# The prologue's shifted rows in full rows of 4 KB, multiplied tile by tile and not split

## What was changed

The prologue's shifted rows are loaded in 15 transfers of whole rows (1,024 columns, 4 KB) in place of 30 of half rows, with a semaphore for each of the five tiles in place of one for each bank. The first slab's four products are four instructions, each behind the two tiles that it needs. No pair of the prologue is split, so its rounding and its subtractions are gone. In the first block ScalarE evacuates the second block's transposes one step earlier (10 in place of 11).

```diff
--- before.py
+++ after.py
@@ -59,7 +59,8 @@
 
 L1_EVEN, L1_ODD = phase(1, 0), phase(1, 1)
 N0, N1 = len(phase(0, 0)), len(L1_EVEN)
-PROLOGUE = phase(0, 0)
+
+PROLOGUE = [slab._replace(split=0) for slab in phase(0, 0)]
 FIRST = (L1_EVEN[:4] + phase(0, 1) + L1_EVEN[4:] + L1_ODD[:4] + phase(0, 0) + L1_ODD[4:] + phase(0, 1))
 BLOCK = L1_EVEN + phase(0, 0) + L1_ODD + phase(0, 1)
 LAST = L1_EVEN + sorted(L1_ODD, key=lambda slab: slab.bank)
@@ -70,7 +71,7 @@
                    "own_shift_1 l1_even_end next_0 next_0_end next_1")
 STEPS = Steps(relu0_odd=1, evacuate_1=None, halve_direct=5, move_dsum=8, join_direct=10, relu1=9, relu0_even=13,
               transpose=16, evacuate=18, own_shift_1=None, l1_even_end=8, next_0=8, next_0_end=12, next_1=20)
-FIRST_STEPS = Steps(relu0_odd=9, evacuate_1=11, halve_direct=13, move_dsum=17, join_direct=20, relu1=12, relu0_even=21,
+FIRST_STEPS = Steps(relu0_odd=9, evacuate_1=10, halve_direct=13, move_dsum=17, join_direct=20, relu1=12, relu0_even=21,
                     transpose=25, evacuate=27, own_shift_1=4, l1_even_end=12, next_0=16, next_0_end=20, next_1=24)
 
 
@@ -177,7 +178,7 @@
         first_transposed = sem("first_transposed")
         first_emb_t = sem("first_emb_t")
         x_stored = sem("x_stored")
-        first_shift = [sem("first_shift_bank_0"), sem("first_shift_bank_1")]
+        first_shift = [sem(f"first_shift_{t}") for t in range(len(SHIFTS))]
         shift_loaded = sem("shift_loaded")
         x_tiles_loaded = [sem("x_tiles_loaded_even"), sem("x_tiles_loaded_odd")]
         h_tiles_loaded = [sem("h_tiles_loaded_even"), sem("h_tiles_loaded_odd")]
@@ -237,14 +238,14 @@
 
         @block.sync
         def _(sp):
-            def load_shift(x_at, p, at=0, cols=COLS, signal=shift_loaded):
-                base = x_at + p * COLS + at
+            def load_shift(x_at, p, signals=[shift_loaded] * len(SHIFTS)):
+                base = x_at + p * COLS
                 for t, shifts in enumerate(SHIFTS):
                     for q, a in enumerate(shifts):
                         src = bass.AP(x_dram.tensor, base + a * BLOCK_COLS,
-                                      [[BLOCK_COLS, FIELDS], [1, cols]])
-                        sp.dma_start(shift_x[q * FIELDS:(q + 1) * FIELDS, t, at:at + cols],
-                                     src).then_inc(signal, 16)
+                                      [[BLOCK_COLS, FIELDS], [1, COLS]])
+                        sp.dma_start(shift_x[q * FIELDS:(q + 1) * FIELDS, t, :],
+                                     src).then_inc(signals[t], 16)
 
             def load_x(x_at, p):
                 base = x_at + p * COLS
@@ -300,8 +301,7 @@
 
             store_first_x()
             sp.wait_ge(x_stored, FIRST_XST)
-            for bank in range(2):
-                load_shift(0, 0, bank * BANK, BANK, first_shift[bank])
+            load_shift(0, 0, first_shift)
             load_x(0, 0)
             store_h(0, 1)
             sp.wait_ge(h_stored[0], 16)
@@ -486,9 +486,6 @@
                                      ACT.Copy).then_inc(high_made, 1)
 
             evacuate_first()
-            for i, slab in enumerate(PROLOGUE):
-                if slab.split:
-                    round_high(PROLOGUE, i, 0, 0)
             relu0(0, 0, N0, True)
             act.wait_ge(weights_in, 16 * 8)
 
@@ -553,6 +550,15 @@
                         h[:, u:u + 1, cols].broadcast_to([PART, XT, PIECE]), ALU.mult)
                 last.then_inc(made, 1)
 
+            def first_multiply():
+
+                for c, (t, u) in enumerate(PROLOGUE[0].group):
+                    dve.wait_ge(first_shift[t], 16 * 3)
+                    dve.wait_ge(first_shift[u], 16 * 3)
+                    last = nc.vector.tensor_tensor(prod[0:K0, 0, c, :], shift_x[0:K0, t, 0:BANK],
+                                                   shift_x[0:K0, u, 0:BANK], ALU.mult)
+                last.then_inc(made, 1)
+
             def subtract(slabs, i, slot, part, k):
 
                 slab = slabs[i]
@@ -641,13 +647,10 @@
             dve.wait_ge(weights_low, 2)
 
             for i, slab in enumerate(PROLOGUE):
-                if slab.first:
-                    dve.wait_ge(first_shift[slab.bank], SHIFT_SEM)
-                multiply(slab, i, 0, shift_x)
-                if i >= LAG:
-                    subtract_behind(PROLOGUE, i, 0)
-            for i in range(len(PROLOGUE), len(PROLOGUE) + LAG):
-                subtract_behind(PROLOGUE, i, 0)
+                if i == 0:
+                    first_multiply()
+                else:
+                    multiply(slab, i, 0, shift_x)
 
             def add_last(bank, end):
 
```

## The computation

```python
e = jnp.stack([tbl_f[ids[:, f]] for f in range(39)], axis=1)     # (2048, 39, 16), f32
x0 = e
z0 = jnp.einsum('bid,bjd->bdij', x0, x0).reshape(B, D, 39 * 39)
cur0 = relu(jnp.einsum('bdk,kl->bld', z0, W0))                   # W0: 1521 x 128
next_h, direct0 = jnp.split(cur0, 2, axis=1)
z1 = jnp.einsum('bid,bjd->bdij', x0, next_h).reshape(B, D, 39 * 64)
cur1 = relu(jnp.einsum('bdk,kl->bld', z1, W1))                   # W1: 2496 x 128
z = jnp.sum(jnp.concatenate([direct0, cur1], axis=1), axis=-1)
y = relu(relu(concat([z, dense_ctx]) @ W_top1 + b_top1) @ W_top2 + b_top2) @ W_top3
```

## Baseline

| what | before |
| --- | --- |
| median of three runs | 1608.24 us |
| the profiled execution's own time | 1604.09 us |
| its span | 1602.3 us |
| TensorE (PE) busy | 1472.6 us, 92% |
| VectorE (DVE) busy | 1430.1 us, 89% |
| ScalarE (ACT) busy | 487.8 us, 30% |
| GpSimd (POOL) busy | 1013.9 us, 63% |
| shift_x loads in full rows / in half rows | 465 of 156 KB / 30 of 78 KB |
| PE busy tenths of the first five of 40 slices (40 us each) | 0 1 6 8 9 |

### Its profile

How to read it: one execution, slowest core, us unless ns; L and a number is a source line. 1 busy time by engine, 2 the same in 40 slices (tenths; PEclk the granted TensorE clock), 3 DMA queues, 4 the chain that set the end, 5 groups by cost and what they waited for, 6 DMA issues and landing times.

```text
span 1602.3 us, 15424 instructions
## 1 busy us (share of the span) xinstructions
PE 1472.6 (92%) x4564; PEld 841.5 (53%) x4564; DVE 1430.1 (89%) x1096; ACT 487.8 (30%) x515; POOL 1013.9 (63%) x642
## 2 busy tenths in 40 slices
PE   0168999999999999999999999999999999999999
PEld 0034555565555555565555655555555655556555
DVE  0157999989999899999999899998999899998995
ACT  0012333333333333233333323333333332323232
POOL 7778888888888778686868868686786830000000
PEclk9979999999999999999999999999999999999999
DMA  3576878967777767676786777767766666785520
GB/s 96 111 174 158 191 173 193 219 157 171 171 170 165 186 169 167 164 169 154 173 188 171 165 169 161 179 163 174 178 162 171 154 169 160 177 201 133 118 59 0
DMA packets 113401, 255.68 MB, mean 160 GB/s; under 512 B 23862, under 2 KB 54303, under 8 KB 113346
## 3 DMA queue, kind: packets, MB, share of 16 engines
q1 hardware_dynamic: 92912, 249.68, 63.1%
q0 software_dynamic: 20416, 5.43, 4.0%
q10 hardware_dynamic: 18, 0.01, 0.0%
HBM read 236.40 MB, written 18.62 MB: 159 GB/s over the span
## 4 chain that ended last, share of the span: by engine, by line
PE 67%; DVE 18%; issue 8%; POOL 2%; DMA 2%; SPq 1%; ACT 0%; DVEq 0%; POOLq 0%; ACTq 0%
PE acc L759 39%; DVE prod L551 9%; PE acc L769 9%; PE acc L765 8%; PE acc L766 8%; DVE low L562 6%; POOL emb L370 2%; PE ps_m L793 2%; DMA shift_x<-x_dram 1%; DVE cur L608 1%; SPq L246 1%; PE ps_m L783 1%; PE ps_m L785 1%; DVE cur L613 1%; PE ps_m L800 0%
## 5 line engine op out<-in xcount | busy, mean ns | idle before, releaser
L370 POOL DMA_INDIRECT emb<-in_tbl,ids_now x624 | 1005.5, 1611 | 282.2 <-issue 187.1
L759 PE MATMUL acc<-prod,w_sb 128*128 128x512 f32 (+1 forms) x2048 | 939.5, 596 | 30.3 <-DVE prod L545 15.5
L551 DVE TENSOR_TENSOR prod<-tile_x,tile_h 128x1280 f32<-128x1280 f32 x512 | 737.3, 1483 | 59.5 <-PE acc L769 34.4
L485 ACT ACTIVATE high<-prod 128x1024 fp32r<-128x1024 f32 (+2 forms) x320 | 365.8, 1143 | 963.7 <-PE acc L769 679.7
L759 PEld LDWEIGHTS acc<-prod,w_sb 128*128 128x128 f32 (+1 forms) x2048 | 387.8, 191 | 399.5 <-issue 358.7
L562 DVE TENSOR_TENSOR low<-prod,high 128x1024 fp32r<-128x1024 f32 (+2 forms) x320 | 423.3, 1323 | 1.5 <-ACT high L485 1.5
L765 PE MATMUL acc<-high,w_high 128*128 128x512 f32 (+1 forms) x704 | 407.1, 578 | 0.0
L545 DVE TENSOR_TENSOR prod<-shift_x 117x2048 f32<-117x2048 f32 (+1 forms) x128 | 258.1, 2017 | 90.5 <-DMA shift_x<-x_dram 63.3
L766 PE MATMUL acc<-high,w_low 128*128 128x512 f32 (+1 forms) x704 | 277.5, 394 | 0.0
L769 PE MATMUL acc<-low,w_high 128*128 128x512 f32 (+1 forms) x704 | 223.5, 406 | 43.5 <-DVE low L562 42.8
L765 PEld LDWEIGHTS acc<-high,w_high 128*128 128x128 f32 (+1 forms) x704 | 133.5, 190 | 94.6 <-issue 73.1
(11 more groups left out here) (49 smaller groups left out, 188.7 us busy)
## 6 DMA issues: line engine op xcount, KB each, us to landing
tile_x<-x_dram SPq DMA_DIRECT2D x160, 512.0 KB, 8.5
shift_x<-x_dram SPq DMA_DIRECT2D x465, 156.0 KB
tile_h<-h_dram SPq DMA_DIRECT2D x128, 512.0 KB, 11.0
emb<-in_tbl,ids_now POOLq DMA_INDIRECT x624, 2.3
h_dram<-next_h SPq DMA_DIRECT2D x32, 256.0 KB, 5.6
x_dram<-emb_t SPq DMA_DIRECT2D x30, 256.0 KB, 2.5
shift_x<-x_dram SPq DMA_DIRECT2D x30, 78.0 KB
x_dram<-emb_t SPq DMA_DIRECT2D x32, 56.0 KB, 2.2
```

Of the source, the lines that this page charges most:

```text
L370: nc.gpsimd.indirect_dma_start(out=emb[:, p, f * DIM:(f + 1) * DIM], out_offset=None, in_=tables[f], in_offset=bass.IndirectOffsetOnAxis(a ...
L485: nc.scalar.activation(high[0:rows, part, 0:slab.split, :], prod[0:rows, slot, tiles, :], ACT.Copy).then_inc(high_made, 1)
L551: last = nc.vector.tensor_tensor(prod[:, slot, :, piece:piece + PIECE], tiles[:, :, cols], h[:, u:u + 1, cols].broadcast_to([PART, XT, PIE ...
L759: last = nc.tensor.matmul(acc, w, prod[0:rows, slot, c, :], start=slab.first and c == 0, stop=slab.last and not slab.split and c == many - 1)
```

## Forecast, written ahead of the run

One prologue chain of loads, products and ReLU was taken to set the gain, with TensorE and VectorE pacing the rest. First product at 70.7 plus 14.4 us ends TensorE at 85.1 instead of 90.3, 5.2 us less: 1603.0 us, range 1599.5 to 1607.0.

## Timing with the edit

About level: a run takes 0.36% less time than it did.

The changed kernel takes 1601.59 us (median of five runs, 1601.11 to 1602.42) against 1608.24 us for the kernel before (five runs, 1605.05 to 1610.82): ratio 0.9964, 95% interval 0.995 to 0.9978, a gain of 6.65 us. Executions of the kernel before differ among themselves by several microseconds: 32 later ones had a median of 1606.82 us and lay between 1602.88 and 1612.06. Against that median the gain is 5.2 us. The profiled execution of before, 1604.09 us, is in the lower part of this range; its pair after took 1602.04 us with a span of 1600.2 us.

A forecast was written before the change was run, and what follows sets the result against it.

The forecast's parts named there:

- The rival, falls of TensorE's clock later on: Raised after the measurement: the 5 us gain arises in later falls of TensorE's clock, not in the prologue; no chance given.
- nothing stops TensorE once the first slab is there: Prologue, from 70.7 us: VectorE writes the other slabs in about 2 us each without subtractions; the second bank is already there.
- All five tiles are in at about 70 us: Prologue loads of shifted rows: 2.4 MB at 223 GB/s take 10.7 us, with 2 us of latency and some gathers between.
- the rival that the prediction named: Prologue queues: x tiles issued 6.5 us earlier delay shifted rows to 80 us; TensorE ends at 95, total 1613; slower 0.05.
- TensorE needs 14.4 us: Prologue's fourteen unsplit pairs, 28 instructions: four at the slow clock, 3.47 us, and 24 at 0.46 us each, 11.0 us.
- TensorE ends at 85.1 instead of 90.3: End of TensorE's prologue work: first product at 70.7 us plus 14.4 us, so 5.2 us less than before.
- What the prologue gains should arrive almost whole: After the prologue: the other 1,500 us, paced by TensorE and VectorE, keep their order, so the gain reaches the end.
- The earlier evacuation: First block, ScalarE evacuating the second block's transposes at step 10 instead of 11: counted as nothing.

## Afterwards

### Why the prediction was right, and where two of its terms were off

The forecast was 1603.0 us (1599.5 to 1607.0), 5.2 us gained; measured were 1601.59 us against 1608.24, which is 6.65 us gained, or 5.2 us against a larger set of 32 executions of the kernel before (median 1606.82 us).

**The main cause.** The change takes away a stall of TensorE in the prologue, so the first next_h is ready earlier, and all behind it moves with it. Either half of the change alone gains most of it: without the splits the kernel took 1601.79 us (5.0 us gained), with full rows 1603.17 us (3.6 us). Three traces of the unchanged prologue have the ReLU of next_h at 90.36, 91.81 and 94.29 us (mean 92.15); three of the changed one at 89.09, 90.11 and 86.81 (mean 88.67). That is 3.5 us. Where the first store of next_h was held back in both kernels until the second block's rows were gathered, the difference of the medians went from 5.2 to 1.5 us (1622.45 against 1620.97 us). Two reservations hang on this. The 1.5 us come from four and five executions and are known to some 2.6 us either way, and the gathers ended earlier in the changed kernel, so the moment was not wholly independent of the change. The rival, falls of TensorE's clock later on, finds no support: the mean granted clocks (0.9902 over 32 executions of the kernel before, 0.9934 over five of the changed one) differ by 10 us at 1.2 GHz, and the first traces of both have these 10 us before 110 us already (0.80 against 0.90 from 60 to 110 us).

How large the gain is in a usual execution is not settled. The traces show 3.5 us at the first ReLU, and 0.8 us of it are lost by the third (below). Both traced executions of the kernel before without the added wait, 1604.09 and 1603.89 us, were faster than its median, and there is no trace of a typical one.

**The stall behind it.** In the kernel before, the low parts of slab 0 come behind the product of slab 2, which waits for the second bank of half rows. TensorE, in program order, waits with slab 1 behind that: it idled for 5.75, 5.27 and 8.49 us in three traces, and its clock fell meanwhile (granted clock 0.51 from 76 to 83 us in the first). The forecast's sentence that nothing stops TensorE once the first slab is there held: in the changed kernel its 28 instructions run in one piece. The second bank came at 76.3, 77.5, 79.1 and 79.7 us in four traces with half rows; the last full-row tile at 72.0, 72.8, 73.0 and 73.9 us in four traces with full rows. From 60 to 66 us half rows moved at 145 to 163 GB/s with a DMA share of 0.78 to 0.88, full rows at 193 to 209 GB/s with a share of 1.01 to 1.05. Each half of the change takes away most of the same stall: without the splits TensorE idled for 2.22 us, and with full rows only its weight loads waited, for 0.18 us.

**"All five tiles are in at about 70 us": off by 2.8 us.** They were in at 72.8; 0.5 us of this is that the store ahead of the loads landed later in this execution (57.3 against 56.8 us). The sum took 2.4 MB at 223 GB/s. From 57 to 73 us the queues moved 3.13 MB at a mean of 195 GB/s: 0.73 MB of it were not shifted rows but, nearly all, x tiles, issued from 63.75 us on (the gathers moved 0.09 MB). At that rate 0.73 MB are 3.7 us. So the rival that the prediction named, x tiles that share the queues and hold up the shifted rows, is there in the traffic, at some 3 us and not at 10; that they caused the delay was not tested by itself.

**"TensorE needs 14.4 us": 15.4 us.** Its first instructions ran at 1.2 GHz for longer than the four that were counted. The timeline of its weight loads in the changed kernel shows where that ended:

```profile
78.91 0.34 PEld L762 LDWEIGHTS acc<-prod,w_sb 117*128 117x128 f32 x1 [0.52 <-issue]
79.76 0.31 PEld L762 LDWEIGHTS acc<-prod,w_sb 117*128 117x128 f32 x1 [0.52 <-issue]
80.31 0.19 PEld L762 LDWEIGHTS acc<-prod,w_sb 117*128 117x128 f32 x1 [0.24 <-issue]
```

A load takes 0.34 us at the lower level and 0.19 at the upper one; the step is at 79.8 us, six microseconds after the first instruction, behind eight of the 28. (The granted clock of the windows reads 1.00 ahead of the first change that a profile records, so the level is read from the loads here.) Four more instructions at 0.85 in place of 0.43 us cost 1.7 us; that the upper level was counted as 0.46 us each gave 0.7 back. In another execution of the same prologue the change came at 76.3 us and all 28 took 13.95 us.

**"TensorE ends at 85.1 instead of 90.3": neither.** It ended at 89.1 us in the profiled execution, and the kernel before ended at 91.8 and 94.3 us in two other traces. The profiled execution that the sum started from took 1604.09 us, where the median is about 1607. Both terms above were too good, and the starting point was too good as well. The errors balance, so that the size of 5.2 us was met so closely is luck; the mechanism, a prologue without a stall, is not.

**"What the prologue gains should arrive almost whole": not in each execution, and on average not shown.** From the first ReLU of next_h to the third it took 99.7 and 99.8 us in two traces of the kernel before, 100.7 and 100.5 us in two with the new prologue, so some 0.8 us were lost. Between the two profiled executions a lead of 1.27 us shrank to 0.30: the loads of the second half took 25.5 in place of 25.0 us, and after the next wait six instructions took 4.29 in place of 3.56 us, as TensorE started 1.03 us earlier but its clock rose later (the granted clock was 0.51 from 155 to 158.6 us in the changed kernel and from 155 to 158.1 us in the other). From the third ReLU to the last block's first-half ReLU all eight traces, of seven kernels, show 1368.3 to 1368.6 us: nothing is gained or lost there, as the forecast had it for the rest of the program.

**The earlier evacuation was counted as nothing:** right; put back to step 11 alone, the changed kernel took 1601.38 us.

### What to carry to other kernels

An engine that takes its work in order, fed by a step that is put off by two slabs, waits for what those two slabs wait for: look, in the first pass through a pipeline, for a deferred step that sits behind a load it doesn't need. Two fixes of one stall need not add up (here 5.0 and 3.6 us alone, 5.2 together), so try each alone before counting both. And where executions of one kernel differ by more than the gain that is looked for, one trace of each side isn't a comparison: hold the stage back behind something that it doesn't set, and see whether the difference of the medians goes away. Check in the traces that it really doesn't set it (here the moment came 2.3 us earlier with the change), and compare scatters only between equal numbers of executions.

### What the runs showed of the hardware

Executions of the kernel before lay between 1602.88 and 1612.06 us. In all eight traces the stretch of some 1368.5 us in the middle is equal within 0.3 us, so the scatter between these comes from the first 190 us and the last 45; no execution above 1606.75 us was traced, the held ones apart. Two parts of it could be read. One is the landing of the first loads: 76.3 to 79.7 us with half rows, 72.0 to 73.9 with full rows. It isn't all of it: with full rows the changed kernel scattered by 1.3 and 3.1 us in five and eight executions, but by 6.5 us in twelve where the splits were kept. Why half rows vary more wasn't tested.

The other is TensorE's clock. A stretch at 1.2 GHz came at a place in one execution and not in another: between 115 and 135 us (mean granted clock 0.91 in two traces, 1.00 in the four others without the added wait), where it cost 1.6 us, and around 1560 us (0.66 in two traces against 1.00), where it cost 1.7 us. Ahead of both, TensorE had been idle for part of the time: 1.87 and 2.71 us just before the first (but 1.58 to 2.33 us in the traces that kept 1.00), and before the second it was busy for only 3.12 of the 5 us from 1555 to 1560, in the first trace of either kernel, of which one fell and one did not. The Trainium skill (TensorE: Matmul & The Clock Gate, section "What's actually happening") says that the monitor behind the clock runs freely and doesn't start anew with a kernel, so that the moment of a change differs from one execution to the next. These traces agree: the same instructions behind similar idle times were granted different clocks.
